# Adjacency tiles of a graph network on one core: all stores on SyncE, sixteen places in one load

## The chip, the cores and the metric

The kernel runs on one core of a Trainium2 chip. The metric is the device time of one execution in microseconds. A run has a profile: one execution recorded instruction by instruction. Engines are PE (TensorE), DVE (VectorE), ACT (ScalarE), POOL (GpSimd) and SP (SyncE, which computes nothing and issues transfers).

## The reference

Four graph layers (attention, ten steps of propagation, neighbour mean, knowledge-graph attention) on 3125 nodes with 64 features and 100000 edges, each on `relu(layernorm(x))` and added to `x`. What matters here is that two layers sum over edges `(src, dst)` with the same edge list:

```python
edge_index = jnp.stack([src, dst])
h = jax.ops.segment_sum(w[:, None] * h[col], row, num_segments=n)   # layer 1, ten times
neigh = jax.ops.segment_sum(messages, dst, num_segments=n_dst)      # layer 2
```

The kernel turns these sums into dense products. It builds two matrices of nodes by nodes, one of edge weights and one of edge counts, cut in 25 x 25 blocks of 128 x 128.

## The kernel before, in words

The edges are first sorted by the pair of their blocks of nodes. A "step" is up to 128 edges of one block pair; there are NS = 1408 steps. For each step the stage `adjacency` (L1242 to L1391) builds a tile of 128 x 2 x 128 numbers: one matrix of weights and one of counts, each a product of two one-hot matrices. Where a block pair has several steps, `carry` keeps the running sum and the later step's tile overwrites the place of the earlier one in the DRAM tensor `adjacency`. Where a tile goes is a number that is known only at run time: `step_place`, a row of 1408 integers in partition 0, written long before this stage.

Steps go in batches of SU = 4, so there are SB = 352 batches, and every tile is in SLOTS = 4 buffers, so a loop of four bodies (a "round") runs 88 times on each engine. The engines share the work of batch n like this:

- ACT (L1320 to L1338): four squares of distances (L1326), a relu (L1330) and a cast to bf16 (L1332) give the source one-hots. It may start once PE has finished batch n - 4. Behind them it runs `store` for batch n - 3 (STORE_LAG), tile 0 of the four (ACT_STORES).
- POOL (L1295 to L1318): copies scalars (L1297) and makes three of four weighted target one-hots (L1307). It, too, waits for PE's batch n - 4.
- DVE (L1340 to L1367): waits for PE's batch n - 2 (LAG) and for the stores of the batch n - 6 to land (`s_st`, since the sums of n - 2 go in the same buffer), makes the bf16 target one-hots (L1356), the fourth weighted one (L1358), and then adds four tiles of batch n - 2 (L1365), each behind the one before it.
- PE (L1369 to L1383): products of batch n, first the four in bf16 (L1377), then the four in float32 (L1381, two passes each). It waits for DVE's, ACT's and POOL's one-hots of batch n and for DVE's sums of batch n - 4.
- SP (L1385 to L1391): runs `store` for tiles 1, 2 and 3 of each batch, in order, and at the end waits for all stores to land.

`store` (L1272 to L1281) loads the places it needs into registers (one on ACT, three on SP), with a check of their range for each (a register step and an instruction SEQ_ASSERT), waits for the four sums of the batch, and issues one transfer of 128 KB for each tile. In the profile the load and the assertions are at L1274 and the stores at L1280. Loads, assertions, waits and the issue of transfers run on the issuing engine's sequencer and are not counted as its busy time. The stage behind this one, `propagate`, reads the finished matrix.

Of the kernel before, what the change touches and what calls it, by code (L numbers as in the profile page):

```python
# [12 lines left out]
P = 128  # L13
N = 3125
F = 64
NB = 25
# [20 lines left out]
STRIPS = 16  # L37
SU = 4
SB = NS // SU
SLOTS = 4  # L40
# [811 lines left out]
def later(n, k):  # L852

    return not isinstance(n, int) or n >= k
# [388 lines left out]
def adjacency(nc, S, k):  # L1243
# [6 lines left out]

    iota, iotab, step_place, carry, a_dram = (k[n] for n in ("iota", "iotab", "step_place", "carry", "a_dram"))
    LAG = 2
    STORE_LAG = 3
    ACT_STORES, SP_STORES = (0,), (1, 2, 3)
    with ExitStack() as st:
        q = Ctx(nc, st, "adj_")
        step_dw, step_src = q.sb("dst_w", [P, NS, 2]), q.sb("src", [P, NS])
# [7 lines left out]
        block_sum = q.sb("sum", [P, SLOTS, SU, 2, P])  # L1265
        ps = q.ps("ps", [P, SLOTS, SU, 2, P])
        s_clear, s_hot, s_scal, s_wd, s_osa, s_osb, s_dist, s_mm, s_sum = (S("adj_" + n) for n in (
            "sums_cleared", "onehots", "scalars", "wd", "os_act", "os_bf16", "dist", "product", "sum"))
        s_go_sp, s_go_act, s_go_pool = S("adj_go_sp"), S("adj_go_act"), S("adj_go_pool")
        s_st = [S(f"adj_stored{u}") for u in range(SLOTS)]  # L1270

        def store(eng, engine, go, n, u, mine):  # L1272

            places = nc.values_load_multi_w_load_instructions(  # L1274
                step_place[:, bass.ds(n * SU + mine[0], len(mine))], engines=(engine,), min_val=0,
                max_val=NB * P * NB + STRIPS - 1)[1]
            eng.wait_ge(s_sum, n * SU + SU)
            eng.sem_inc(go, 1)
            for j, place in zip(mine, places):
                eng.dma_start(a_dram[:, bass.ds(place, P, NB)].rearrange("t p c -> p t c"),  # L1280
                              block_sum[:, u, j]).then_inc(s_st[u], 16)  # L1281

        def batches(eng, body, last):

            for i in range(SLOTS):
                body(i, i % SLOTS)
            with eng.Fori(1, SB // SLOTS) as r:
                for u in range(SLOTS):
                    body(r * SLOTS + u, u)
            for i in range(SB, last + 1):  # L1290
                body(i, i % SLOTS)

        with nc.Block() as block:
            @block.gpsimd
            def _(pool):  # L1295
                def take(n, u):
                    nc.gpsimd.tensor_copy(scal[:, u % 2], step_dw[:, bass.ds(n * SU, SU), :]).then_inc(s_scal, 1)  # L1297

                def body(n, u):
                    if not isinstance(n, int) or n + 1 < SB:  # L1300
                        take(n + 1, u + 1)
                    if later(n, SLOTS):
                        pool.wait_ge(s_mm, n - SLOTS + 1)
                    pool.wait_ge(s_scal, n + 1)
                    pool.sem_inc(s_go_pool, 1)
                    for j in range(1, SU):
                        ins = nc.gpsimd.tensor_scalar(wd[:, u, j, :], iota[:], scal[:, u % 2, j, 0:1],  # L1307
                                                      scal[:, u % 2, j, 1:2], ALU.is_equal, ALU.mult)
                    ins.then_inc(s_wd, 1)
                    pool.wait_ge(s_wd, n + 1)  # L1310
                take(0, 0)
                for i in range(SLOTS):
                    body(i, i)
                with pool.Fori(1, SB // SLOTS - 1) as r:
                    for u in range(SLOTS):
                        body(r * SLOTS + u, u)
                for i in range(SB - SLOTS, SB):
                    body(i, i % SLOTS)  # L1318

            @block.scalar  # L1320
            def _(act):
                def body(n, u):
                    if later(n, SLOTS):
                        act.wait_ge(s_mm, n - SLOTS + 1)
                    for j in range(SU):
                        ins = nc.scalar.activation(dist[:, j, :], iota[:], ACT.Square, scale=-1.0,  # L1326
                                                   bias=step_src[:, bass.ds(n * SU + j, 1)])
                    ins.then_inc(s_dist, 1)
                    act.wait_ge(s_dist, n + 1)
                    nc.scalar.activation(os_[:, u], dist[:], ACT.Relu, bias=1.0, scale=-1.0).then_inc(s_osa, 1)  # L1330
                    act.wait_ge(s_osa, n + 1)
                    nc.scalar.copy(os_b[:, u], os_[:, u]).then_inc(s_osb, 1)  # L1332
                    if later(n, STORE_LAG):
                        store(act, mybir.EngineType.Activation, s_go_act, n - STORE_LAG, (u - STORE_LAG) % SLOTS,
                              ACT_STORES)
                batches(act, body, SB - 1)
                for n in range(SB - STORE_LAG, SB):
                    store(act, mybir.EngineType.Activation, s_go_act, n, n % SLOTS, ACT_STORES)  # L1338

            @block.vector  # L1340
            def _(dve):
                nc.vector.memset(block_sum[:], 0.0).then_inc(s_clear, 1)
                dve.wait_ge(s_clear, 1)
                names = iota[:].rearrange("p (o n) -> p o n", o=1).to_broadcast([P, SU, P])

                def body(n, u):
                    m, um = n - LAG, (u - LAG) % SLOTS
                    hot = not isinstance(n, int) or n < SB
                    add = not isinstance(n, int) or n >= LAG
                    if add:  # L1350
                        dve.wait_ge(s_mm, m + 1)
                        if not isinstance(n, int) or m >= SLOTS:
                            dve.wait_ge(s_st[um], (m - um) * (16 * SU // SLOTS))
                    if hot:
                        dst = step_dw[:, bass.ds(n * SU, SU), 0:1].to_broadcast([P, SU, P])
                        nc.vector.tensor_tensor(od_b[:, u], dst, names, ALU.is_equal)  # L1356
                        at = bass.ds(n * SU, 1)
                        nc.vector.tensor_scalar(wd[:, u, 0, :], iota[:], step_dw[:, at, 0], step_dw[:, at, 1],  # L1358
                                                ALU.is_equal, ALU.mult).then_inc(s_hot, 1)
                    for j in range(SU):  # L1360
                        if add:
                            before = block_sum[:, um, j - 1] if j else block_sum[:, (um - 1) % SLOTS, SU - 1]
                            if not isinstance(n, int) or m * SU + j >= 1:
                                dve.wait_ge(s_sum, m * SU + j)
                            nc.vector.scalar_tensor_tensor(block_sum[:, um, j], before, carry[:, bass.ds(m * SU + j, 1)],  # L1365
                                                           ps[:, um, j], ALU.mult, ALU.add).then_inc(s_sum, 1)
                batches(dve, body, SB - 1 + LAG)  # L1367

            @block.tensor  # L1369
            def _(pe):  # L1370
                def body(n, u):
                    pe.wait_ge(s_hot, n + 1)
                    pe.wait_ge(s_osb, n + 1)
                    if later(n, SLOTS):
                        pe.wait_ge(s_sum, (n - SLOTS + 1) * SU)
                    for j in range(SU):
                        nc.tensor.matmul(ps[:, u, j, 1, :], os_b[:, u, j, :], od_b[:, u, j, :], start=True, stop=True)  # L1377
                    pe.wait_ge(s_osa, n + 1)
                    pe.wait_ge(s_wd, n + 1)
                    for j in range(SU):  # L1380
                        mm = nc.tensor.matmul(ps[:, u, j, 0, :], wd[:, u, j, :], os_[:, u, j, :], start=True, stop=True)  # L1381
                    mm.then_inc(s_mm, 1)
                batches(pe, body, SB - 1)  # L1383

            @block.sync  # L1385
            def _(sp):
                def body(n, u):
                    store(sp, mybir.EngineType.SP, s_go_sp, n, u, SP_STORES)
                batches(sp, body, SB - 1)
                for u in range(SLOTS):  # L1390
                    sp.wait_ge(s_st[u], SB // SLOTS * SU * 16)  # L1391

# [763 lines left out]
```

## Time and profile before

| | us |
|---|---|
| median of 3 executions | 8123.33 (8121.65 to 8125.29) |
| the profiled execution | 8131.71 |
| its span | 8129.9 |
| the stage `adjacency` in it | 4277 to 5597 |

In the profile's tables a group of instructions has its count, its busy time and the mean of one. A timeline line has the start, the length, the engine and its operation, merged where equal instructions follow one another; in brackets stands how long the engine had been without counted work and what the profile takes for the releaser. ACTq and SPq are the sequencers' own instructions, such as the issue of a transfer.

### The profile page before, as it was taken

The page shows a single profiled execution, that of the slowest core. Times are in us where ns is not written, and L with a number is a line of the kernel's source. Part 1 is how long each engine was busy: PE and PEld are TensorE (multiplying, and loading weights), DVE is VectorE, ACT ScalarE, POOL GpSimd, SP SyncE. Part 2 cuts the span into 40 slices and gives each one's busy share as a digit, 9 for nine tenths or more (in the row PEclk, how much of TensorE's full clock was granted, in tenths as well). Part 3 has the DMA queues.
Part 4 walks back from the last instruction along what each step waited for, and adds up shares of the span by engine and source line. Part 5 has one row for each costly group of instructions (what it writes and reads, how often), then busy time and mean ns, then how long its engine had stood idle before and what let it go on. Part 6 is the DMA issues. An engine that isn't in the chain of part 4 may idle for free. (4 is left out here: it accounts for less than half of the span.)

```text
span 8129.9 us, 142469 instructions
## 1 busy us (share of the span) xinstructions
PE 6503.0 (80%) x32672; PEld 4191.7 (52%) x32672; DVE 4795.3 (59%) x12407; ACT 3086.4 (38%) x6909; POOL 4719.2 (58%) x5520
## 2 busy tenths in 40 slices
PE   4888885699999999999966666666888876887886
PEld 4777784355555555555535555553333333555554
DVE  7333332588888888888867777773010011555553
ACT  3333331233333333333316666663000000555553
POOL 2777775177777777777718888883000000777773
PEclk8655556699999999999975555556999977899996
DMA  5222226232232332232304444446777756555555
GB/s 171 45 45 45 45 45 38 76 87 85 84 87 85 85 87 84 86 87 84 86 18 127 142 141 141 142 141 250 286 282 290 290 126 140 135 136 133 134 135 69
DMA packets 1110313, 974.10 MB, mean 120 GB/s; under 512 B 472217, under 2 KB 995754, under 8 KB 1088609
## 3 DMA queue, kind: packets, MB, share of 16 engines
q1 hardware_dynamic: 774683, 665.54, 26.3%
q0 software_dynamic: 122880, 258.93, 13.2%
q10 hardware_dynamic: 212678, 48.78, 3.3%
q8 instruction: 32, 0.52, 0.0%
q14 instruction: 40, 0.33, 0.0%
HBM read 715.81 MB, written 256.22 MB: 120 GB/s over the span
## 5 line engine op out<-in xcount | busy, mean ns | idle before, releaser
L1885 POOL DMA_INDIRECT kgate_ns<-kgat_nodes,kgate_idx x880 | 858.4, 975 | 1605.8 <-DVE kgate_idx L1972 1334.1
L958 POOL DMA_INDIRECT gate_glr<-gat_gl,gate_idx x880 | 1053.7, 1197 | 236.7 <-issue 220.9
L626 POOL DMA_INDIRECT edge_records<-place_rec,place_placei x800 | 951.0, 1189 | 307.3 <-issue 305.2
L1307 POOL TENSOR_SCALAR adj_wd<-iota,adj_scalars 128x128 f32<-128x128 f32 x1056 | 1011.9, 967 | 126.2 <-PE adj_ps L1381 125.4
L1160 DVE CUSTOM_DVE_ANT_0 gate_junk<-gate_b,gate_mask 128x512 bf16<-128x512 f32 x1320 | 875.6, 689 | 129.4 <-PE gate_b L1050 128.9
L1525 PE MATMUL prop_ps<-prop_ab,prop_g 128*64 128x512 f32 (+1 forms) x3500 | 755.1, 572 | 155.8 <-DMA prop_ab<-adjacency 148.9
L1055 PE MATMUL gate_a<-gate_msg,gate_oh 128*128 128x390 f32 x1760 | 711.7, 506 | 114.0 <-DVE gate_msg L1149 114.0
L1365 DVE SCALAR_TENSOR_TENSOR adj_sum<-adj_sum,carry,adj_ps 128x256 f32<-128x256 f32 x1408 | 672.9, 478 | 143.5 <-PE adj_ps L1381 1.9
L1381 PE MATMUL adj_ps<-adj_os,adj_wd 128*128 128x128 f32 x2816 | 708.4, 433 | 0.0
L1042 PE MATMUL gate_s<-gate_oht,gate_grb 128*128 128x512 f32 x1320 | 676.7, 594 | 0.0
L1381 PEld LDWEIGHTS adj_ps<-adj_os,adj_wd 128*128 128x128 f32 x2816 | 641.3, 332 | 0.0
L1326 ACT ACTIVATE adj_dist<-iota,adj_src 128x128 f32<-128x128 f32 x1408 | 449.8, 390 | 453.5 <-DVE adj_sum L1365 390.1
L1525 PEld LDWEIGHTS prop_ps<-prop_ab,prop_g 128*64 128x64 f32 x3500 | 268.4, 142 | 641.7 <-issue 543.0
L1377 PE MATMUL adj_ps<-adj_od_b,adj_os_b 128*128 128x128 bf16 x1408 | 212.4, 306 | 461.4 <-ACT adj_os_b L1332 200.5
L955 POOL TENSOR_SCALAR gate_oh<-iota,gate_dl 128x128 f32<-128x128 f32 x880 | 517.0, 600 | 46.3 <-POOL gate_idx L951 46.3
L1443 DVE COPY prop_uT<-prop_ps 128x512 f32<-128x512 f32 x30 | 20.8, 692 | 860.9 <-PE prop_ps L1525 828.5
L569 PE MATMUL place_krow<-ident,place_keys 125*125 125x125 f32 x1600 | 368.3, 423 | 181.0 <-ACT place_keys L597 179.1
L1001 ACT CAST gate_c<-gate_r 96x512 bf16<-96x512 f32 x220 | 128.1, 582 | 969.5 <-PE gate_r L1066 969.5
L1055 PEld LDWEIGHTS gate_a<-gate_msg,gate_oh 128*128 128x128 f32 x1760 | 319.1, 191 | 318.6 <-DVE gate_msg L1149 166.7
L1050 PE MATMUL gate_b<-gate_parts,gate_sel 96*128 96x512 bf16 x1320 | 468.4, 382 | 18.0 <-DVE gate_nmx L1160 2.5
L1040 PEld LDWEIGHTS gate_s<-ident,gate_glr 128*128 128x128 f32 x2640 | 314.4, 148 | 308.6 <-issue 300.3
L995 ACT ACTIVATE gate_fifth<-gate_s 128x512 f32<-128x512 f32 x660 | 391.4, 594 | 147.9 <-PE gate_s L1042 127.4
(324 smaller groups left out, 12348.7 us busy)
## 6 DMA issues: line engine op xcount, KB each, us to landing
prop_ab<-adjacency SPq DMA_DIRECT2D x169, 1600.0 KB, 8.4
adjacency<-adj_sum SPq DMA_DIRECT2D x1056, 128.0 KB, 1.9
kgate_dlrow<-kgate_dst_by_tile SPq DMA_DIRECT2D x220, 256.0 KB
adjacency<-adj_sum ACTq DMA_DIRECT2D x352, 128.0 KB, 1.8
gate_grb<-gat_gr SPq DMA_DIRECT2D x220, 192.0 KB
sagee_rows<-adjacency SPq DMA_DIRECT2D x25, 1600.0 KB, 15.0
edge_records<-empty SPq DMA_DIRECT2D x1, 30192.0 KB, 104.8
kgate_er<-edge_records SPq DMA_DIRECT2D x220, 128.0 KB
```

Source lines behind the costliest of these rows:

```text
L626: nc.gpsimd.indirect_dma_start(out=rec_dram, out_offset=bass.IndirectOffsetOnAxis(ap=placei[:, u, j:j + 1], axis=0), in_=rec[:, u, j, :], ...
L955: ins = nc.gpsimd.tensor_scalar(oh[:, u, j, :], iota[:], dl[:, u, j:j + 1], None, ALU.is_equal)
L958: nc.gpsimd.indirect_dma_start(out=glr[:, u, j, :], out_offset=None, in_=gl_dram, in_offset=bass.IndirectOffsetOnAxis(ap=idx[:, u, j:j + 1 ...
L1042: nc.tensor.matmul(ps_s[:, a, :], grb[:, u, a * P:(a + 1) * P], oht[:, u, :], start=False, stop=True, skip_group_check=True).then_inc(s_s, 1)
L1050: nc.tensor.matmul(ps_b[:, hd % 2, :], sel[:, hd, :], parts[:, (u - 1) % 2, :], start=True, stop=True).then_inc(s_bc, 1)
L1055: mm = nc.tensor.matmul(ps_a[:, 0:H * HW], oh[:, (u - 2) % 4, j, :], msg[:, u % 2, j].rearrange("p h f -> p (h f)"), start=(j == 0), stop= ...
L1160: nc.vector.tensor_tensor_reduce(junk[:, hd % 2, :], ps_b[:, hd % 2, :], mask[:, (u - 1) % 4, :], -1.0, 3.0e38, ALU.add, ALU.min, nmx[:, h ...
L1307: ins = nc.gpsimd.tensor_scalar(wd[:, u, j, :], iota[:], scal[:, u % 2, j, 0:1], scal[:, u % 2, j, 1:2], ALU.is_equal, ALU.mult)
L1365: nc.vector.scalar_tensor_tensor(block_sum[:, um, j], before, carry[:, bass.ds(m * SU + j, 1)], ps[:, um, j], ALU.mult, ALU.add).then_inc( ...
L1381: mm = nc.tensor.matmul(ps[:, u, j, 0, :], wd[:, u, j, :], os_[:, u, j, :], start=True, stop=True)
L1525: mm = nc.tensor.matmul(ps[half, i + 1, 0:w], g[:, b, :], ab[:, place_of(b), c:c + w], start=(b < 2), stop=(b >= NB - 2))
L1885: nc.gpsimd.indirect_dma_start(out=ns[:, u, j, 0:2 * F], out_offset=None, in_=nd_dram, in_offset=bass.IndirectOffsetOnAxis(ap=idx[:, u, j: ...
```

## The change

ACT stores no tile any more. SP stores all four tiles of each batch. It loads the places of sixteen tiles, those of a round of four batches, with one call ahead of the round, and without a check of their range. The waits of SP for the sums of each batch stay, the number of stores and of bytes too, and DVE's wait for landed stores as well. The order of SP's instructions is: load, then four times (wait, four stores).

```diff
-    STORE_LAG = 3
-    ACT_STORES, SP_STORES = (0,), (1, 2, 3)
...
-        def store(eng, engine, go, n, u, mine):
-
-            places = nc.values_load_multi_w_load_instructions(
-                step_place[:, bass.ds(n * SU + mine[0], len(mine))], engines=(engine,), min_val=0,
-                max_val=NB * P * NB + STRIPS - 1)[1]
-            eng.wait_ge(s_sum, n * SU + SU)
-            eng.sem_inc(go, 1)
-            for j, place in zip(mine, places):
-                eng.dma_start(a_dram[:, bass.ds(place, P, NB)].rearrange("t p c -> p t c"),
-                              block_sum[:, u, j]).then_inc(s_st[u], 16)
...
-                    if later(n, STORE_LAG):
-                        store(act, mybir.EngineType.Activation, s_go_act, n - STORE_LAG, (u - STORE_LAG) % SLOTS,
-                              ACT_STORES)
                 batches(act, body, SB - 1)
-                for n in range(SB - STORE_LAG, SB):
-                    store(act, mybir.EngineType.Activation, s_go_act, n, n % SLOTS, ACT_STORES)
...
-                def body(n, u):
-                    store(sp, mybir.EngineType.SP, s_go_sp, n, u, SP_STORES)
-                batches(sp, body, SB - 1)
+                def stores(first):
+                    places = nc.values_load_multi_w_load_instructions(
+                        step_place[:, bass.ds(first * SU, SLOTS * SU)], engines=(mybir.EngineType.SP,), min_val=0,
+                        max_val=NB * P * NB + STRIPS - 1,
+                        skip_runtime_bounds_check_because="a step's place is a clamped block number times P, or a strip "
+                                                          "of the spare rows, for any edge list")[1]
+                    for u in range(SLOTS):
+                        sp.wait_ge(s_sum, first * SU + (u + 1) * SU)
+                        sp.sem_inc(s_go_sp, 1)
+                        for j in range(SU):
+                            sp.dma_start(a_dram[:, bass.ds(places[u * SU + j], P, NB)].rearrange("t p c -> p t c"),
+                                         block_sum[:, u, j]).then_inc(s_st[u], 16)
+                stores(0)
+                with sp.Fori(1, SB // SLOTS) as r:
+                    stores(r * SLOTS)
```

## Rows read from the trace of the kernel before

**Rows 1.** Windows: length, busy PE, PEld, DVE, ACT, POOL, clock, DMA share, GB/s.
```profile
4930.00:5250.00 320.00, 208.03 (x1032) 183.12 (x1032) 241.40 (x517) 217.78 (x518) 265.31 (x345) 0.50 0.48 141
```

**Rows 2.** Timeline of ACT, mid-stage: start us, length us, engine, line, operation.
```profile
4801.51 0.38 ACTq L1280 DMA_DIRECT2D adjacency<-adj_sum  x1
...
4803.40 0.63 ACT L1330 ACTIVATE adj_os<-adj_dist 128x512 f32<-128x512 f32 x1
4804.06 0.62 ACT L1332 CAST adj_os_b<-adj_os 128x512 bf16<-128x512 f32 x1
4805.15 0.38 ACTq L1280 DMA_DIRECT2D adjacency<-adj_sum  x1
4805.67 1.28 ACT L1326 ACTIVATE adj_dist<-iota,adj_src 128x128 f32<-128x128 f32 x4 [0.99 <-DVE adj_sum L1365]
...
4809.76 1.28 ACT L1326 ACTIVATE adj_dist<-iota,adj_src 128x128 f32<-128x128 f32 x4 [1.51 <-DVE adj_sum L1365]
```

**Rows 3.** Timelines of DVE and PE, mid-stage.
```profile
4797.08 2.32 DVE L1365 SCALAR_TENSOR_TENSOR adj_sum<-adj_sum,carry,adj_ps 128x256 f32<-128x256 f32 x4
...
4804.92 0.61 PE L1377 MATMUL adj_ps<-adj_od_b,adj_os_b 128*128 128x128 bf16 x4 [1.21 <-DVE adj_wd L1358]
4805.31 2.02 PE L1381 MATMUL adj_ps<-adj_os,adj_wd 128*128 128x128 f32 x8
```

**Rows 4.** Waits of SP's queue from 4277 to 5600 us: total us, times, longest.
```profile
SPq L1278 <- DVE adj_sum L1365: 9.5, 1, 9.5
```

**Rows 5.** SP's stores (timeline, then instructions by tile: count, ns min/median/max) and DVE's last sums.
```profile
4802.12 1.50 SPq L1280 DMA_DIRECT2D adjacency<-adj_sum  x3
4805.77 0.37 SPq L1280 DMA_DIRECT2D adjacency<-adj_sum  x1
5594.42 1.48 SPq L1280 DMA_DIRECT2D adjacency<-adj_sum  x3
5584.05 2.03 DVE L1365 SCALAR_TENSOR_TENSOR adj_sum<-adj_sum,carry,adj_ps 128x256 f32<-128x256 f32 x4 [1.59 <-PE adj_ps L1381]
L1280 SPq DMA_DIRECT2D adjacency<-adj_sum x1056: 372/372/417, 4288.6 to 5595.5; - x176
L1280 SPq MOVE adjacency<-adj_sum x1056: 29/29/38, 4288.5 to 5595.5; - x176
DMA to landing us min/median/max: 1.8/1.9/3.8
```

**Rows 6.** Instructions of one line: count, ns min/median/max, first to last start; five stretches.
```profile
L1274 SPq TENSOR_LOAD <-step_place x352: 672/901/1600, 4277.4 to 5592.4; - x176
L1274 SPq TENSOR_LOAD <-step_place x1: 672/672/672, 4277.4 to 4277.4; - x1
L1274 SPq TENSOR_LOAD <-step_place x1: 897/897/897, 4800.1 to 4800.1; - x1
L1274 ACTq TENSOR_LOAD <-step_place x1: 455/455/455, 4800.5 to 4800.5; - x1
L1274 SPq TENSOR_LOAD <-step_place x2: 890/894/898, 5588.8 to 5592.4; - x2
L940 SPq TENSOR_LOAD <-gblk x173: 263/270/278, 2008.0 to 3989.3; - x173
```

**Rows 7.** Timelines of DVE and POOL in the stage's second round.
```profile
4291.11 0.69 DVE L1356 TENSOR_TENSOR adj_od_b<-adj_dst_w,iota 128x512 bf16<-128x512 f32 x1
...
4303.78 0.70 DVE L1356 TENSOR_TENSOR adj_od_b<-adj_dst_w,iota 128x512 bf16<-128x512 f32 x1 [0.19 <-issue]
4289.25 2.34 POOL L1307 TENSOR_SCALAR adj_wd<-iota,adj_scalars 128x128 f32<-128x128 f32 x3
...
4292.05 2.34 POOL L1307 TENSOR_SCALAR adj_wd<-iota,adj_scalars 128x128 f32<-128x128 f32 x3
...
4301.22 2.34 POOL L1307 TENSOR_SCALAR adj_wd<-iota,adj_scalars 128x128 f32<-128x128 f32 x3
```

**Rows 8.** Timelines of POOL and DVE, mid-stage.
```profile
4803.95 2.94 POOL L1307 TENSOR_SCALAR adj_wd<-iota,adj_scalars 128x128 f32<-128x128 f32 x3 [0.37 <-PE adj_ps L1381]
...
4803.89 0.69 DVE L1356 TENSOR_TENSOR adj_od_b<-adj_dst_w,iota 128x512 bf16<-128x512 f32 x1 [0.26 <-PE adj_ps L1381]
```

More of the change, by code:

```diff
@@ L1268, in adjacency @@
             "sums_cleared", "onehots", "scalars", "wd", "os_act", "os_bf16", "dist", "product", "sum"))
-        s_go_sp, s_go_act, s_go_pool = S("adj_go_sp"), S("adj_go_act"), S("adj_go_pool")
+        s_go_sp, s_go_pool = S("adj_go_sp"), S("adj_go_pool")
         s_st = [S(f"adj_stored{u}") for u in range(SLOTS)]
-        def store(eng, engine, go, n, u, mine):
-            places = nc.values_load_multi_w_load_instructions(
-                step_place[:, bass.ds(n * SU + mine[0], len(mine))], engines=(engine,), min_val=0,
-                max_val=NB * P * NB + STRIPS - 1)[1]
-            eng.wait_ge(s_sum, n * SU + SU)
-            eng.sem_inc(go, 1)
-            for j, place in zip(mine, places):
-                eng.dma_start(a_dram[:, bass.ds(place, P, NB)].rearrange("t p c -> p t c"),
-                              block_sum[:, u, j]).then_inc(s_st[u], 16)
         def batches(eng, body, last):
```

## The prediction, made before the changed kernel ran

> **What bounds the kernel now.** The time before is 8123.3 us (median of 3). The sum below is made against the profiled execution, 8131.7 us, of which the span is 8129.9 us; that is 0.1% over the median, and the difference found is taken off the median. I read, in this order, the page (where the stage lies), the grouped lines and windows of the stage, its waits, and then the two engines that issue stores, instruction by instruction.
>
> The stage runs from about 4277 to 5597 us. It has 352 batches of four tiles. In any stretch of it no compute engine is full: over 320 us POOL is busy 265 us, DVE 241, ACT 218, PE 208 at half clock [rows 1]. One batch takes 3.7 us, yet costs ACT 1.28 + 0.63 + 0.62 us, DVE about 3.2 (0.69 for its comparison, 2.32 for the four sums), PE 2.4 us [rows 2, 3, 8].
>
> The timeline of ACT shows who holds the batch. After the cast of one batch ends, 1.0 us passes to the next square (4804.68 to 4805.67), 1.5 us at the turn of the loop, and in this gap stands ACT's store [rows 2]. The reader must not believe the releaser in brackets, "DVE adj_sum": ACT's body stores the batch three before its own, whose sums ended at 4797.08 + 2.32 = 4799.4, over 5 us ahead of the issue at 4805.15 [rows 2, 3]. The gap is instructions that are not counted as busy: a load of the place, its assertion, the wait (already met), the store's issue. PE's next product follows the cast by 0.24 us [rows 2, 3]. So ACT never stands still: 4809.76 - 1.51 - 4805.67 = 2.58 us of work, 1.0 us of store three times a round and 1.5 us once, (4 x 2.58 + 3 x 1.0 + 1.5) / 4 = 3.71 us, the whole batch.
>
> SP is full as well. It waited for the sums once, for the first batch [rows 4]. From 4300 to 5580 us there is no wait at all. Its first store of batch 0 is issued at 4288.6, that of batch 351 at 5594.42, so a round takes 4 x 1305.8 / 351 = 14.88 us; its whole work to the end of the last issue (5594.42 + 1.48) is 1307.3 us, and it ends 9.8 us behind the last sum (5586.1) [rows 4, 5]. Two sequencers, both full, is what the change touches.
>
> **What leaves ACT.** 352 loads (0.46 us), assertions and issues go, so ACT falls to its 2.58 us of work and a little for the loop. Its wait for PE four batches back stays and is met. ACT then has over 0.6 us to spare in each batch. Nothing else is queued on it.
>
> **What SP does after.** Per round of four batches it does one load of sixteen places and sixteen stores, no assertion.
> - Stores: three take 1.50 us, one issue 0.37, so one follows another by (1.50 - 0.37) / 2 = 0.564 us, and four take 3 x 0.564 + 0.372 = 2.06 us [rows 5].
> - Between batches SP now lets 4805.77 - (4802.12 + 1.50) = 2.15 us pass between two stores. In it are the load (0.90), three assertions and about 0.11 us of the load's address (a short register step and its gap). An assertion, with its register step and the gaps, costs 0.27 us: SP takes 1.1 us from the end of its load to its store with three (4800.1 + 0.897 to 4802.12), ACT 0.55 us with one (from its load at 4800.5 + 0.455 to its store at 4801.51); (1.1 - 0.55) / 2 = 0.27 [rows 2, 5, 6]. What stays for wait and increment is 2.15 - 0.90 - 0.81 - 0.11 = 0.33 us.
> - The loop's turn: a round takes 14.88 us now, and 4 x (2.15 + 1.50) is 14.60, so 0.28 us.
> - The round without its load: 4 x (2.06 + 0.33) + 0.11 + 0.28 = 9.9 us.
> - The fourth store per batch is the one that ACT gives away; it adds 352 x 0.564 = 199 us to SP. The three assertions take away 352 x 0.81 = 285 us. These two alone make SP 86 us shorter; the rest is the loads.
>
> The Trainium skill ("Trainium Kernel Development and Optimization", Key Constraints) says that issuing from several engines at once saves only the sequencers' issue time; that speaks against this change, since that time is what binds here, and by it alone SP would come to 1307 + 199 = 1506 us.
>
> **The load of sixteen, L**, is the unknown. Three places take 0.672 us where no store is in flight yet (the first load) and 0.90 us otherwise, also in the last two loads, when ACT is done. One place takes SP 0.270 us elsewhere [rows 6]. From below: (0.672 - 0.270) / 2 = 0.201 us for each further place, L = 0.27 + 15 x 0.201 = 3.3 us. From above: (0.901 - 0.270) / 2 = 0.316, L = 5.0 us. A store lands 1.9 us after its issue [rows 5], so it is in flight for only the first 1.5 us behind SP's last issue. I charge the four places of that time at the dear rate, the others at the cheap one: 3.3 + 4 x 0.115 = 3.75 us, nearer to the first load since most of the long load has no store beside it. A round is 9.9 + 3.75 = 13.65 us, 3.41 us a batch, against 14.88.
>
> By the Trainium skill ("Runtime: NRT & Kernel Launch", Instruction fetch mechanics) a register load costs some 200 ns per register even in bulk. By it L would be an estimated 3.2 us and SP would save about 158 us, which is 7966 us; the first load agrees, the 350 others are dearer.
>
> **Sum.** Eighty-eight rounds, less the first load and its gaps, which lie ahead of the first sum: 88 x 13.65 - 4.45 = 1196.8 us, for 1307.3: 110.5 us less. At the start SP catches up with DVE (2.39 us a batch in the burst against 3.17) and waits for sums in the first rounds: I give 3 us back. That leaves 107.5 us: 8131.7 becomes 8024, the median 8016 us. With L = 3.3 the gain is about 150 us (7973), with L = 5.0 it is 2 us (8121).
>
> **What the stall of 3.75 us in each round does.** Four slots hold the sums. DVE's body waits until the store of four batches ago has landed. In a burst SP frees a slot each 2.39 us, then none for about 6.5 us; DVE takes 3.17 us for a batch [rows 7], so it works through the four in 12.7 us of the 13.65. SP needs the first sum of a round some 6 us after it is made. The buffer covers the stall, and I charge nothing; without that cover each round would lose up to 3.75 us. The wait of SP for the sums stays, with the next stores queued behind it, as before.
>
> **Who is late next.** DVE with nothing to wait for took 4303.78 - 4291.11 = 12.67 us for a round, 3.17 a batch [rows 7]. POOL took 11.97 us a round then, with 2.34 us for its three products; now they take up to 2.94, since each body starts together with DVE's comparison [rows 7, 8]. PE needs 2.4 us even at 1.2 GHz. So SP at 13.65 us a round stays last, by a small margin.
>
> **Rivals.**
> - POOL becomes the bound. If every body of it keeps colliding with DVE: 2.90 + 0.45 (copy and gaps, 2.80 a body less 2.34 [rows 7]) + 0.07 (loop) = 3.42 us a batch, 350 x 3.42 from 4291.1 ends DVE at 5488, 98 us sooner, and SP's tail falls from 9.8 us to about 3: 105 us, 8018 us. For it: its busy share. Against it: it is up to four batches ahead and its early pace. The time is the forecast's.
> - SP is quicker than I think (a load under 2.8 us), and DVE binds: 350 x 3.168 = 1109 us, 186 + 7 us less: 7930 us. Against it: no row has a place under 0.2 us.
> - The load stays at the dear rate throughout: L = 5.0, 14.9 us a round, no change, 8121 us. For it: the last two loads, 0.89 us with ACT idle.
> - Slower: the register step that precedes each assertion (0.15 us on SP) doesn't vanish wholly but leaves a copy of each place, some 0.06 us for each (a MOVE of 0.029 us with a gap like it [rows 5]), on top of L = 5.0: 15.9 us a round, 88 x 15.9 - 5.9 = 1393 us, 8209 us. It decides once load and copies pass 5.0 us together. At L = 3.75 the same copies leave a gain of some 22 us.
> - The change doesn't do what it says: for the stores the diff excludes it; for the assertion it is the case above.
>
> **How the numbers follow.** Forecast (SP bound, L from 3.3 to 4.6): 0.57. POOL bound: 0.15. DVE bound: 0.07. No change: 0.13. Slower: 0.08. The predicted time is 8016 us. The range leaves out the DVE case and the slower one (0.15 together) and takes in both ends of L: 7955 to 8125 us. A difference under 0.2% (16 us) can't be told from none here. Faster by more: 0.57 + 0.15 + 0.07, 0.79; within: 0.13; slower: 0.08.
>
> **What would show it.** Right: 88 loads on SP of 3.3 to 4.6 us each; stores 0.56 us apart; no SEQ_ASSERT at that line; one wait of SP for sums at the start and few after; ACT at 2.5 us of work per batch, idle until PE; the releaser of DVE's comparison a landed store; slot to slot 13.2 to 14.4 us. Wrong: SP waiting for sums in each round (then DVE or POOL binds), a load near 5 us, copies behind it, or stores that are issued more slowly sixteen in a row. A faster stage that starts the next one's loads sooner should change nothing there.

## The result, and the profile after

The changed kernel takes 7926.99 us (median of 4, 7919.89 to 7931.13) against 8122.49 us for the kernel before (median of 4). The ratio is 0.9763, with a 95% interval of 0.9747 to 0.9778. That is 195.5 us less. The forecast was 107.5 us less, 8016 us, and the range began at 7955 us: the result lies outside it. It is the time of the rival that had the least chance, DVE as the bound, 7930 us.

The profiled execution took 7919.89 us, 7 us under the median of its kernel, with a span of 7917.9 us. First, SP: instructions by tile (count, ns min/median/max, first to last start), and its queue's waits from 4300 to 5250 us.

```profile
L1370 SPq TENSOR_LOAD <-step_place x88: 992/1160/1282, 4281.1 to 5389.8; - x88
...
L1379 SPq DMA_DIRECT2D adjacency<-adj_sum x1408: 372/372/405, 4292.3 to 5400.2; - x176
...
DMA to landing us min/median/max: 1.8/1.9/2.1
...
SPq L1377 <- DVE adj_sum L1347: 105.5, 151, 0.8
```

There is the miss. A load of sixteen places takes 1.16 us, not 3.75. In the kernel before, a load of three took 0.90 us [rows 6]. In this stretch SP waits for sums 151 times in some 300 batches, every second one, where it had waited once in the whole stage [rows 4]. The prediction had named waits in each round as a sign of being wrong. SP's work, from its first issue to the end of its last, is 5400.2 + 0.4 - 4292.3 = 1108.3 us, for 1307.3 before [rows 5]: 199 us less.

Then DVE, its sums over the whole stage and a timeline in mid-stage; it answers to [rows 7].

```profile
L1347 DVE SCALAR_TENSOR_TENSOR adj_sum<-adj_sum,carry,adj_ps x1408: 467/479/483, 4290.1 to 5397.0; 128x256 f32<-128x256 f32 x176
...
4863.07 0.69 DVE L1338 TENSOR_TENSOR adj_od_b<-adj_dst_w,iota 128x512 bf16<-128x512 f32 x1
4863.68 0.34 DVE L1340 TENSOR_SCALAR adj_wd<-iota,adj_dst_w 128x128 f32<-128x128 f32 x1
4863.94 2.31 DVE L1347 SCALAR_TENSOR_TENSOR adj_sum<-adj_sum,carry,adj_ps 128x256 f32<-128x256 f32 x4
4866.17 0.68 DVE L1338 TENSOR_TENSOR adj_od_b<-adj_dst_w,iota 128x512 bf16<-128x512 f32 x1
```

No line here has an idle time in brackets, and a body takes 3.10 us (4863.07 to 4866.17). With the turn of the loop a batch takes (5397.0 - 4290.1) / 351.75 = 3.15 us (1407 of the 1408 sums, four a batch), close to the 3.17 us that DVE had in the second round of the kernel before, with nothing to wait for. Mid-stage, the kernel before had a bracket before the comparison: DVE had stood idle for 0.26 us, until PE released it [rows 8].

ACT and PE, timelines, answer to [rows 2, 3]:

```profile
4862.24 0.62 ACT L1319 CAST adj_os_b<-adj_os 128x512 bf16<-128x512 f32 x1
4863.37 1.28 ACT L1313 ACTIVATE adj_dist<-iota,adj_src 128x128 f32<-128x128 f32 x4 [0.51 <-PE adj_ps L1363]
...
4864.15 0.60 PE L1359 MATMUL adj_ps<-adj_od_b,adj_os_b 128*128 128x128 bf16 x4 [0.92 <-DVE adj_wd L1340]
4864.55 2.02 PE L1363 MATMUL adj_ps<-adj_os,adj_wd 128*128 128x128 f32 x8
```

PE starts at 4864.15, 0.13 us behind the end of DVE's weighted one-hot (4863.68 + 0.34). ACT's cast that ends at 4862.86 isn't that batch's but a later one's: counted through the trace, the cast of a batch now ends 7.5 us before the batch's first product, for 0.24 us in the kernel before. ACT waits for PE in its turn. ACT has left the path. POOL's three products take 2.35 to 2.43 us instead of up to 2.94 [rows 8]:

```profile
4860.54 2.35 POOL L1294 TENSOR_SCALAR adj_wd<-iota,adj_scalars 128x128 f32<-128x128 f32 x3
4863.08 0.74 POOL L1284 COPY adj_scalars<-adj_dst_w 128x8 f32 x1 [0.18 <-POOL adj_wd L1294]
4863.80 2.43 POOL L1294 TENSOR_SCALAR adj_wd<-iota,adj_scalars 128x128 f32<-128x128 f32 x3
```

DVE's comparison now falls on POOL's short copy (0.74 us here, 0.19 alone), not on the products. POOL has become full as well: it waits for no other engine. But it holds nobody. The three products that end at 4860.54 + 2.35 = 4862.89 are needed at 4864.55, and over the middle of the stage this lead is 1.4 to 1.7 us. So two engines run without a stop, and only DVE's one-hot is what PE waits for. The stretch of 320 us that stands in [rows 1] reads like this (length, then busy PE, PEld, DVE, ACT, POOL, clock, DMA share, GB/s):

```profile
4930.00:5250.00 320.00, 245.28 (x1218) 216.04 (x1219) 275.10 (x609) 256.36 (x611) 292.57 (x407) 0.50 0.56 166
```

The stage accounts for it: 199 us, less 3.7 us by which it starts later in this execution (first load at 4281.1 for 4277.4 [rows 6]), is 195 us. The two profiled executions differ by 211.8 us. The rest lies in the next stage, whose code is untouched; its products, before and after (count, ns, first to last start, shapes):

```profile
L1525 PE MATMUL prop_ps<-prop_ab,prop_g x3500: 272/592/1117, 5609.3 to 6546.2; 128*64 128x512 f32 x167, 128*64 128x128 f32 x28
```

```profile
L1519 PE MATMUL prop_ps<-prop_ab,prop_g x3500: 272/592/1115, 5414.0 to 6336.0; 128*64 128x512 f32 x167, 128*64 128x128 f32 x28
```

936.9 us and 922.0 us: 15 us that the medians don't have, and that I don't count as the change's. PE's granted clock over this stage was 0.96 in the execution before and 0.98 in the one after.

### The profile page after: what moved, and what is told of

It is laid out like the page before. It is cut to its first block and busy times, and to the rows that moved or that the text cites. A ratio compares the mean times of both kernels' runs of the same rounds, so it can differ in the third digit from the quotient of the medians.

```text
span 7917.9 us, 137725 instructions
## 1 busy us (share of the span) xinstructions
PE 6499.9 (82%) x32672; PEld 4203.9 (53%) x32672; DVE 4766.2 (60%) x12407; ACT 3084.8 (39%) x6908; POOL 4656.3 (59%) x5520
## 5 line engine op out<-in xcount | busy, mean ns | idle before, releaser
L1294 POOL TENSOR_SCALAR adj_wd<-iota,adj_scalars 128x128 f32<-128x128 f32 x1056 | 851.8, 815 | 5.9 <-POOL adj_wd L1294 0.2
L1118 DVE TENSOR_TENSOR gate_lr<-gate_s,gate_fifth 128x512 f32<-128x512 f32 x660 | 435.0, 681 | 17.2 <-ACT gate_fifth L995 17.2
```

## Experiments

Theory G, formed on seeing the load: four places that fill an aligned group are read at once, and every other place is read alone. ACT bound the kernel before, and DVE binds the kernel after. The rivals: places are cheap wherever they lie and SP's loads were dear through crowding (C); SP was the bound; the assertions did little.

**What a load costs by itself.** The first try, `e1_load_sizes`, put unchecked loads ahead of SP's first wait:

```diff
+                probe(1, 0)
+                probe(1, 1)
...
+                probe(16, 1)
                 stores(0)
```

> The kernel after, with twelve more loads on SP ahead of its first wait, where it stands idle for some 10 us: 1 place at places 0 and 1, 2 at 0, 3 at 0 and 1, 4 at 0, 1 and 2, 8 at 0 and 1, 16 at 0 and 1 of the row. Their values aren't used. Theory G (groups): four places that fill an aligned group of four are read at once, for 0.25 to 0.3 us; any other place is read alone for 0.2 us each. Then 3 places cost 0.67 us from either start, 4 from place 0 0.27 us, 4 from place 1 or 2 0.87, 16 from place 0 1.0 us, 16 from place 1 between 1.6 (three groups still found) and 3.3 us (none). Rival C (crowding): a place costs 0.06 us beyond the first wherever it lies, and SP's three cost 0.67 to 0.9 us in the kernel before only because ACT and the stores used the same path; then 3 cost 0.39, 4 0.45, 8 0.7, 16 1.2 us from any start. The time stays at that of the kernel after, 7927 us, under both, or up to 3 us more.

Its one execution took 7919.78 us, and no such load is in its trace, which has only the 88 of the rounds: a load whose values nothing uses is left out of the program. It tells nothing of loads. With the assertions that keep them, `e5_load_sizes_checked`:

```diff
+                def probe(count, at):
+                    nc.values_load_multi_w_load_instructions(
+                        step_place[:, at:at + count], engines=(mybir.EngineType.SP,), min_val=0,
+                        max_val=NB * P * NB + STRIPS - 1)
+                probe(1, 0)
...
+                probe(8, 1)
```

> The twelve unused loads of the first experiment left no instruction, so eleven are made again with assertions, which keep them: 1, 2 and 3 places from places 0 and 1 of the row, 4 from 0, 1 and 2, 8 from 0 and 1, all on SP ahead of its first wait. Theory G (an aligned group of four is one read of 0.25 to 0.3 us, each other place a read of its own of 0.2 us): 1 place 0.27; 2 places 0.47; 3 places 0.67; 4 from place 0 0.3, from 1 and 2 0.87; 8 from 0 0.55 to 0.6, from 1 1.1 to 1.7 us. Rival C (0.06 us for each place beyond the first, wherever it lies): 0.27, 0.33, 0.39, 0.45, 0.70 us from any start.

Its one execution took 7925.97 us. The loads in order of time, each from a stretch of its own (1 place at 0; 2 at 0 and at 1; 3 at 0 and at 1; 4 at 0, 1 and 2; 8 at 0 and 1; 1 at 1 has 273 ns too):

```profile
L1382 SPq TENSOR_LOAD <-step_place x1: 273/273/273, 4276.3 to 4276.3; - x1
L1382 SPq TENSOR_LOAD <-step_place x1: 475/475/475, 4277.4 to 4277.4; - x1
L1382 SPq TENSOR_LOAD <-step_place x1: 462/462/462, 4278.5 to 4278.5; - x1
L1382 SPq TENSOR_LOAD <-step_place x1: 676/676/676, 4279.4 to 4279.4; - x1
L1382 SPq TENSOR_LOAD <-step_place x1: 663/663/663, 4280.9 to 4280.9; - x1
L1382 SPq TENSOR_LOAD <-step_place x1: 308/308/308, 4282.4 to 4282.4; - x1
L1382 SPq TENSOR_LOAD <-step_place x1: 869/869/869, 4283.7 to 4283.7; - x1
L1382 SPq TENSOR_LOAD <-step_place x1: 866/866/866, 4285.6 to 4285.6; - x1
L1382 SPq TENSOR_LOAD <-step_place x1: 532/532/532, 4287.5 to 4287.5; - x1
L1382 SPq TENSOR_LOAD <-step_place x1: 1676/1676/1676, 4290.4 to 4290.4; - x1
```

One, two and three places cost 0.27, 0.47 and 0.67 us from either start, 0.20 us for each further one: the prediction's lower rate. Four from place 0 cost 0.31 us, less than two; four from 1 or 2 cost 0.87. Eight cost 0.53 or 1.68 us by their start. Theory G stands as a rule of prices (the trace shows lengths, not reads), in its stricter form: from place 1 even the group inside isn't found (0.27 + 7 x 0.20 = 1.67). Theory C falls. So the sixteen places of a round are four reads: 0.31 + 3 x 0.22 = 0.98 us; 0.99 us was the first one in the kernel after, ahead of all stores, and 1.16 us the median of all.

**The same load from the wrong start.** `e6_load16_shifted` moves the row of places by one place:

```diff
-        step_place = cs.sb("step_place", [1, NS], I32, side="right")
+        step_place = cs.sb("step_place", [1, NS + 16], I32, side="right")[:, 1:NS + 1]
```

> The kernel after with the row of places moved by one place (4 bytes), so that the load of sixteen starts outside an aligned group. If every place is then read alone, L is what the prediction had, 3.3 to 5.0 us, a round of SP 13.2 to 14.9 us, and the time 7970 to 8120 us. If the three groups inside are still read as groups, L is 1.6 to 2.2 us, a round of SP 11.5 to 12.1 us, under DVE's 12.67, and the time stays at 7920 to 7930 us. Rival C (place and start don't matter): L 1.2 us, same time. Only the load's length tells the last two apart.

7988.52 us, ratio 0.9834 (0.9817 to 0.985), 61.5 us over the kernel after. Its loads, and what DVE waited for (us in total, times, longest):

```profile
L1370 SPq TENSOR_LOAD <-step_place x88: 3270/3450/3570, 4280.0 to 5469.7; - x88
...
L1379 SPq DMA_DIRECT2D adjacency<-adj_sum x1408: 372/372/1217, 4291.2 to 5482.4; - x176
```

```profile
SPq L1377 <- DVE adj_sum L1347: 0.8, 1, 0.8
...
DVE adj_od_b L1338 <- DMA adjacency<-adj_sum: 57.7, 70, 0.9
```

The code's index is still a multiple of sixteen; what moved is where the row lies. So the place in memory decides. This is the kernel that the prediction described. L is 3.45 us, between its 3.3 and 3.75; SP never waits but once; DVE waits for landed stores, 70 times. A round is 4 x (1191.2 - 1.7) / 351 = 13.56 us, where 9.9 + 3.45 is 13.35 (the 1.7 us are the three stores between the first and the last of a batch). By the prediction's sum L = 3.45 gives 7990 us, and 7988.5 us was measured.

**The assertions put back** on the sixteen, `e2_with_assertions`:

```diff
                         step_place[:, bass.ds(first * SU, SLOTS * SU)], engines=(mybir.EngineType.SP,), min_val=0,
-                        max_val=NB * P * NB + STRIPS - 1,
-                        skip_runtime_bounds_check_because="a step's place is a clamped block number times P, or a strip "
-                                                          "of the spare rows, for any edge list")[1]
+                        max_val=NB * P * NB + STRIPS - 1)[1]
```

> The kernel after with the assertion on each of the sixteen places put back; nothing else. Theory: an assertion costs 0.27 us of SP as before, 16 x 0.27 = 4.3 us a round, so a round of SP is 9.9 + 1.2 + 4.3 = 15.4 us, more than the 14.9 us of the kernel before: SP binds, 88 x 0.5 = 44 us over the kernel before, 8166 us. Rival: the assertions were a small part and it was the grouped load that did it; then a round stays near 12.7 us and the time at 7927 to 7950 us. In between (0.17 us each, no gaps): 13.8 us a round, 8025 us.

8146.79 us, ratio 1.0032 (1.0019 to 1.0044): slower than the kernel before, by 27 us where 44 were expected.

```profile
L1370 SPq TENSOR_LOAD <-step_place x88: 986/1257/1271, 4277.9 to 5607.7; - x88
...
L1377 SPq DMA_DIRECT2D adjacency<-adj_sum x1408: 372/372/1759, 4289.1 to 5622.1; - x176
```

A round of SP is 4 x (1333.0 - 1.7) / 351 = 15.17 us, so an assertion costs some (15.17 - 9.9 - 1.26) / 16 = 0.25 us. Without the assertions' removal nothing of the gain is left.

**Four places in each batch** instead of sixteen in each round, `e3_load_four`:

```diff
...
+                        places = load((first + u) * SU)
                         sp.wait_ge(s_sum, first * SU + (u + 1) * SU)
...
-                            sp.dma_start(a_dram[:, bass.ds(places[u * SU + j], P, NB)].rearrange("t p c -> p t c"),
+                            sp.dma_start(a_dram[:, bass.ds(places[j], P, NB)].rearrange("t p c -> p t c"),
```

> The kernel after, but SP loads the four places of each batch in the batch (start a multiple of four) instead of sixteen once a round. Theory G: an aligned group of four costs 0.3 us, SP needs 2.06 + 0.33 + 0.11 + 0.3 = 2.8 us a batch, under DVE's 3.17, so 7927 us as the kernel after, within 5 us. Rival (a load has a high fixed cost, and sixteen at once is what saves): 0.9 to 1.2 us a load, 3.4 to 3.7 us a batch, 8010 to 8110 us.

7918.87 us, ratio 0.9756 (0.9739 to 0.9772), the same as the kernel after.

```profile
L1370 SPq TENSOR_LOAD <-step_place x352: 297/307/491, 4282.7 to 5399.4; - x176
```

The sixteen at once aren't needed. A load of four from a multiple of four is.

**The assertions alone taken away**, from the kernel before, `e4_no_assertions`:

```diff
                 step_place[:, bass.ds(n * SU + mine[0], len(mine))], engines=(engine,), min_val=0,
-                max_val=NB * P * NB + STRIPS - 1)[1]
+                max_val=NB * P * NB + STRIPS - 1,
+                skip_runtime_bounds_check_because="a step's place is a clamped block number times P, or a strip "
+                                                  "of the spare rows, for any edge list")[1]
```

> The kernel before without the assertions, on ACT and on SP; stores divided as before, loads of one and of three places. Theory: ACT binds the kernel before; it loses one assertion a batch, 0.27 us of 3.71, so 343 x 0.27 = 93 us less, 8030 us, and SP (3.71 - 0.81 = 2.9 us) now waits for sums. Rival: SP binds it; then SP falls below DVE and the time goes to 7930 us.

7973.03 us, ratio 0.9818 (0.9801 to 0.9834): 147 us less, three quarters of the whole gain, and more than the 93 us that one assertion of ACT is worth.

```profile
L1274 SPq TENSOR_LOAD <-step_place x352: 671/1278/1574, 4274.9 to 5444.3; - x176
L1274 ACTq TENSOR_LOAD <-step_place x352: 275/279/593, 4284.4 to 5439.7; - x176
```

ACT's own load fell as well, from 0.46 us [rows 6] to 0.28 us: 0.27 + 0.18 = 0.45 us a batch, less 0.03 us that its store's issue grew (411 ns for 378), times 343 is 144 us. Against the expectation SP didn't come to wait for sums: its load of three grew from 0.90 to 1.28 us. That two further runs had to sort out.

**SP's load made cheap, ACT left as it is.** `e7_sp_loads_four` (with assertions) and `e10_act_keeps_one` (without) read SP's three places with an aligned load of four:

```diff
-                step_place[:, bass.ds(n * SU + mine[0], len(mine))], engines=(engine,), min_val=0,
+                step_place[:, bass.ds(n * SU, 1 if len(mine) == 1 else SU)], engines=(engine,), min_val=0,
...
+            places = places[mine[0]:]
```

> The kernel before, stores divided and checked as before, but SP loads all four places of a batch, from a multiple of four, and uses the last three. Theory G: SP's load falls from 0.90 us to 0.3 us, at the price of one more assertion (0.27 us). Since ACT binds the kernel before, its time changes only by what ACT's own load (0.46 us, 0.28 alone) gets back: 0 to 60 us less, 8060 to 8120 us, and SP now waits for sums. Rival (SP was the bound): 350 x 0.33 = 115 us less, 8005 us, and SP still never waits. Rival C: SP's load 1.0 us or more, SP 0.3 us a batch slower, 8220 us.

> The kernel without assertions, stores divided as before (ACT one, SP three), and SP's three places read with a load of four from a multiple of four. It is the fourth run with SP's load cut from 1.27 us to 0.31. Theory: ACT binds there with 2.58 us of work and 0.7 us of store a batch, 3.27 us, so SP's cheaper load brings only what ACT's issue gets back from collisions: 0 to 30 us less than that run's 7973, 7945 to 7970 us, with SP waiting for sums. Rival (SP was full there too and bound it): SP falls to 2.3 us a batch and DVE binds, 7927 us.

With assertions: 8075.22 us, ratio 0.9939 (0.9922 to 0.9955), 48 us less than before. Without: 7966.02 us, ratio 0.9805 (0.9789 to 0.9821), 7 us under the fourth run; the two intervals overlap, so that difference isn't told from none. Loads of the seventh, then SP's load and the waits of SP and PE in the tenth:

```profile
L1274 SPq TENSOR_LOAD <-step_place x352: 298/597/653, 4274.8 to 5542.7; - x176
L1274 ACTq TENSOR_LOAD <-step_place x352: 275/279/484, 4284.3 to 5536.5; - x176
```

```profile
L1274 SPq TENSOR_LOAD <-step_place x352: 297/600/655, 4274.9 to 5433.8; - x176
...
SPq L1281 <- DVE adj_sum L1368: 185.1, 290, 1.0
...
PE adj_ps L1380 <- ACT adj_os_b L1335: 247.2, 285, 1.1
```

In the tenth SP's load came down to 0.60 us and not to the 0.31 that was expected. It still settles who binds without the assertions. SP stands idle for 185 us there, ACT still holds PE, and the time is that of the fourth run: ACT was the bound, SP wasn't, though in the fourth SP showed no wait. In the seventh the gain of 48 us is nearly what ACT's load got back (0.18 us), less its longer issue (439 ns for 378): 0.12 us x 350 = 42 us. There SP showed no wait, though the expectation had it waiting: with a load of 0.60 us for 0.90 and a fourth assertion it is about as full as before.

For the kernel before, its own trace says who binds. From batch 20 to batch 300 PE's first product starts 0.23 to 0.28 us behind ACT's cast of the same batch, each time. SP starts to store a batch 6.0 to 6.4 us behind its last sum, and that distance doesn't grow. The one wait through which SP can hold the others inside the stage is DVE's for landed stores, and DVE has no such wait there. In the eighth run, below, where SP does bind, it has. The waits of DVE's comparison, in the kernel before from 4300 to 5580 us and then in the eighth run from 4300 to 5250 us (us in total, times, longest):

```profile
DVE adj_od_b L1356 <- PE adj_ps L1381: 171.8, 340, 1.1
DVE adj_od_b L1356 <- issue: 0.2, 1, 0.2
```

```profile
DVE adj_od_b L1350 <- DMA adjacency<-adj_sum: 145.4, 176, 1.2
```

**The store moved alone.** `e8_four_on_sp`: the kernel before, all four stores on SP, a checked load of four places, from a multiple of four, in each batch.

```diff
-    STORE_LAG = 3
-    ACT_STORES, SP_STORES = (0,), (1, 2, 3)
+    SP_STORES = (0, 1, 2, 3)
...
-                    if later(n, STORE_LAG):
-                        store(act, mybir.EngineType.Activation, s_go_act, n - STORE_LAG, (u - STORE_LAG) % SLOTS,
-                              ACT_STORES)
...
```

> The kernel before with all four stores on SP and none on ACT; SP still loads in each batch (now four places from a multiple of four) and still asserts each. Theory: SP then needs 2.06 for the stores, 0.33 for the wait, 0.11 + 0.31 for the load, 4 x 0.27 for assertions and 0.07 for its loop, 3.96 us a batch for 3.72 before: 352 x 0.24 = 84 us slower, 8205 us, though ACT stands idle. Rival (the load counts per place, 0.87 us for four): 4.5 us a batch, 8400 us. Rival (ACT's relief counts for something by itself): under 8120 us.

8218.86 us, ratio 1.0118 (1.0101 to 1.0135): 95 us slower with ACT free.

```profile
L1279 SPq DMA_DIRECT2D adjacency<-adj_sum x1408: 372/372/418, 4291.0 to 5691.2; - x176
```

(1400.2 - 1.7) / 351 = 3.98 us a batch, for 3.96 worked out from the prediction's parts. Had the load been one of four single reads it would have been 4.5.

**Does DVE bind the kernel after, and is there more?** `e9_onehots_between` puts DVE's one-hots between its sums:

```diff
-                    if hot:
-                        dst = step_dw[:, bass.ds(n * SU, SU), 0:1].to_broadcast([P, SU, P])
-                        nc.vector.tensor_tensor(od_b[:, u], dst, names, ALU.is_equal)
...
                             nc.vector.scalar_tensor_tensor(block_sum[:, um, j], before, carry[:, bass.ds(m * SU + j, 1)],
                                                            ps[:, um, j], ALU.mult, ALU.add).then_inc(s_sum, 1)
+                        if hot and j == 0:
+                            dst = step_dw[:, bass.ds(n * SU, SU), 0:1].to_broadcast([P, SU, P])
+                            nc.vector.tensor_tensor(od_b[:, u], dst, names, ALU.is_equal)
+                        if hot and j == 1:
+                            at = bass.ds(n * SU, 1)
+                            nc.vector.tensor_scalar(wd[:, u, 0, :], iota[:], step_dw[:, at, 0], step_dw[:, at, 1],
+                                                    ALU.is_equal, ALU.mult).then_inc(s_hot, 1)
```

> The kernel after, but DVE makes its two one-hots between its sums (sum 0, comparison, sum 1, weighted one-hot, sum 2, sum 3). A sum waits for the one before it, which shows as 0.61 us from sum to sum with 0.48 us of work; two of these waits are then filled. Theory (DVE binds the kernel after): 2 x 0.13 = 0.26 us less of 3.17 a batch, 350 x 0.26 = 91 us less than the kernel after, 7835 us, with SP (11.1 us a round) still under it. Rival (POOL binds next, at 2.8 us of its own and up to 0.6 us where DVE's comparison holds it up): 3.1 to 3.3 us a batch, 7900 to 7970 us.

7843.28 us, ratio 0.9654 (0.9638 to 0.967): 84 us under the kernel after, and faster than both kernels. DVE, timeline:

```profile
4801.99 0.69 DVE L1345 TENSOR_TENSOR adj_od_b<-adj_dst_w,iota 128x512 bf16<-128x512 f32 x1
4802.59 0.48 DVE L1341 SCALAR_TENSOR_TENSOR adj_sum<-adj_sum,carry,adj_ps 128x256 f32<-128x256 f32 x1
4802.98 0.34 DVE L1348 TENSOR_SCALAR adj_wd<-iota,adj_dst_w 128x128 f32<-128x128 f32 x1
4803.24 1.09 DVE L1341 SCALAR_TENSOR_TENSOR adj_sum<-adj_sum,carry,adj_ps 128x256 f32<-128x256 f32 x2
4804.53 0.48 DVE L1341 SCALAR_TENSOR_TENSOR adj_sum<-adj_sum,carry,adj_ps 128x256 f32<-128x256 f32 x1 [0.20 <-DVE adj_sum L1341]
4804.93 0.69 DVE L1345 TENSOR_TENSOR adj_od_b<-adj_dst_w,iota 128x512 bf16<-128x512 f32 x1
```

A body takes 4804.93 - 4801.99 = 2.94 us for 3.10. Nothing but DVE's order was changed, and the kernel shortened. One more thing changed with it: DVE's operations fall elsewhere on POOL's, whose full batch shortened as well (its copy from 0.48 us to 0.33 on average). That POOL wasn't the bound rests on the traces of both kernels: PE's first product starts 0.13 us behind DVE's one-hot in each batch, and POOL's products are ready 1.4 us or more before they are needed. So DVE was the bound. `e11_three_between` cuts the comparison in two to fill the third gap as well:

```diff
-                        if hot and j == 0:
-                            dst = step_dw[:, bass.ds(n * SU, SU), 0:1].to_broadcast([P, SU, P])
-                            nc.vector.tensor_tensor(od_b[:, u], dst, names, ALU.is_equal)
-                        if hot and j == 1:
+                        if hot and j < 2:
+                            h = slice(2 * j, 2 * j + 2)
+                            dst = step_dw[:, bass.ds(n * SU + 2 * j, 2), 0:1].to_broadcast([P, 2, P])
+                            nc.vector.tensor_tensor(od_b[:, u, h], dst, names[:, h], ALU.is_equal)
+                        if hot and j == 2:
```

> The ninth run (one-hots between the sums) with the comparison cut in two halves, so that all three waits between sums of a batch are filled. Theory (DVE still binds there, 2.93 us a batch): one more wait of 0.13 us filled, less 0.06 us for one more instruction: 0.07 to 0.13 us a batch less, 7797 to 7818 us. Rival (SP with 2.77 us a batch, or POOL with 2.8 us and DVE's collisions, is next): no more than 20 us less, 7823 to 7843 us, or slower, since two comparisons hold POOL up twice.

7869.02 us, ratio 0.9677 (0.9661 to 0.9693): 26 us slower than the ninth. The rival holds. PE now waits for POOL:

```profile
PE adj_ps L1365 <- POOL adj_wd L1294: 214.8, 301, 1.7
```

## Why the prediction was wrong, point by point

- **Who bound the kernel before** (ACT, all of 3.71 us a batch; the profile's "DVE adj_sum" not to be believed): right. PE started 0.24 us behind ACT's cast; in the tenth run SP stood idle and nothing was gained beyond the fourth; in the fourth ACT lost 0.42 us a batch and the kernel 147 us. "SP is full as well" was right as a reading and wrong as a warning: no engine waited for SP's stores, and its fullness was partly loads that stretch.
- **What leaves ACT**: right. It waits for PE now, with the cast of a batch 7.5 us ahead of its products.
- **Stores 0.564 us apart, wait and increment 0.33, assertion 0.27, 9.9 us a round without its load**: right; the sums made of them came out within 2%. The eighth run came out at 3.98 us a batch for 3.96, the sixth 13.56 us a round for 13.35; the second gave 0.25 us for an assertion.
- **L, the load of sixteen**: this step failed. I had 3.75 us, with bounds of 3.3 and 5.0; it is 1.16 us. I took the price of a place from loads of one and three, both single reads, and held that price fixed for any number: "no row has a place under 0.2 us" was true, and was no evidence, since no row had an aligned group. The diff had the difference in form: the old load had three places, from place 1 of a batch, the new one sixteen, from a multiple of sixteen. The bound from below should have been open. Where the load is made of single reads (the sixth run) the prediction's sum is right to 2 us.
- **By the Trainium skill** ("Runtime: NRT & Kernel Launch", Instruction fetch mechanics) a register costs some 200 ns even in bulk. The Trainium skill's page says it of registers loaded from HBM, and here they come from a row of partition 0. The fifth run agrees for single reads, 0.20 us each, and not for groups: 0.31 us for four, 0.53 for eight. By that page of the Trainium skill alone the estimate was 7966 us, and 7927 us was measured; the measurement decides.
- **The stall in each round is covered by the four slots**: right. The kernel after has too short a load to try it, but the sixth run has one of 3.45 us: SP waited for sums for 0.8 us in 1000, so the pause cost nothing beyond SP's own time.
- **Who is late next**: by the rows DVE, at 3.17 us a batch, stood 0.24 us under SP. With L at 1.16 us SP needs (9.9 + 1.16) / 4 = 2.77 us and DVE is last, measured at 3.15. The rival's working, 7930 us, was right to 3 us; it had 0.07 because its condition, a load under 2.8 us, was held unlikely.
- **POOL as the bound**: it didn't come. The comparison slid off POOL's products onto its copy, and POOL, though full, stayed 1.4 us ahead. It came in the eleventh run, at 7869 us.
- **Slower through copies left behind**: none is there; between the load and the first store stand only the wait and the store's own steps.

Of the 195.5 us the runs give 147 to the assertions, and some 40 to taking the store off ACT (the third run against the tenth, which differ in who stores tile 0 and loads its place). SP's cheaper load between them gives the 7 us that aren't told from none. In the 147 are some 60 us of ACT's own load, which fell from 0.46 to 0.28 us; it also fell when SP's load alone was made cheap, in the seventh run. In another order the parts differ: with the assertions kept, the store's move costs 95 us with a load of four in each batch, and 27 us with one load of sixteen in each round.

## What to carry to other kernels

Where an engine looks idle but the next batch starts late, add up what its sequencer does: a checked load and one store took ACT 1.1 us a batch, and the profile put that on another engine's work. An engine that never stands still need not be the bound, as SP before and POOL after show: look for who waits for it. Load places in fours, from a multiple of four in memory, and drop a range check where the value is clamped already: 0.31 us instead of 0.87 for four places, and 0.25 us less for each. A price taken from rows of one form is no bound for another form; where a size, a start or a stride changes too, leave the bound open on that side, or give the rival that needs it more than a small chance.

## What the runs showed of the hardware

- A load of registers costs SP 0.27 us for one, 0.20 us for each further one, but 0.31 us for four, 0.53 for eight and 0.98 to 1.16 us for sixteen that start at a multiple of four. From place 1, eight cost 1.68 us and sixteen 3.45 us: the start decides for the whole load.
- A load takes longer beside other work. SP's three places took 0.67 us ahead of all stores, and 0.90 us behind SP's own stores when ACT was done (the last load of the fourth run, the line below, and the last two of the kernel before [rows 6]). While ACT loaded and stored too they took 1.28 us in the fourth run, but 0.90 us in the kernel before. Four places from a multiple of four took 0.31 us with all stores on SP (third run) and 0.60 us with one on ACT (tenth run), and the two kernels differ in nothing else. So ACT's share stretches SP's load; by which of its instructions, and why just that far, isn't settled.

```profile
L1274 SPq TENSOR_LOAD <-step_place x1: 904/904/904, 5444.3 to 5444.3; - x1
```

- One comparison of DVE holds POOL up: its three products took 2.34 us free and 2.94 us together with the comparison, and its small copy 0.74 us where it takes 0.19 us free.
- The granted clock in the stage stayed at 0.50, that is 1.2 GHz, in the kernel before and after. In the ninth run it was 0.67 on average over 320 us, with PE issuing 1311 products for 1218.

```profile
4900.00:5220.00 320.00, 219.85 (x1311) 193.29 (x1312) 284.40 (x656) 273.48 (x658) 289.58 (x438) 0.67 0.60 178
```
